# Softmax probabilities turned by an on-chip transfer into the place of their low part, with the weights of the context products read at a step of eight elements

## The diff under test

The scratch in DRAM and the tile pt_raw go. Four transfers per chunk move the transposed probabilities from probs straight into pt_lo, once the context products of the tile before have read that chunk. ScalarE rounds pt_hi out of pt_lo, and GpSimd subtracts pt_hi from pt_lo in place, both in the order of memory. Within a chunk the index of the key group (m, eight of them) is now the innermost, so the transpose writes with a step of eight elements, and the weights of one product are 128 elements at a step of eight. The keys of k are put into the matching order by the activation that writes k, which reads PSUM and writes the tile in a permuted order. The queries are loaded, rounded and split one tile earlier than before, and a copy of scores waits for the move of a chunk where it waited for its store.

```diff
--- before.py
+++ after.py
@@ -143,9 +143,9 @@
         probs = sb("probs", [P, NCH + 1, CHUNK])
 
 
-        pt_raw = sb("pt_raw", [P, 2, NQ, KT, QUAD])
-        pt_lo = sb("pt_lo", [P, NCH, KT, P], F32R)
-        pt_hi = sb("pt_hi", [P, NCH, KT, P], F32R)
+        pt_lo = sb("pt_lo", [P, NCH, NQ, QUAD * KT], F32R)
+        pt_hi = sb("pt_hi", [P, NCH, NQ, QUAD * KT], F32R)
+        sb("clear_of_projection", [P, 2 * BLK * NO])
         ct_hi = sb("ct_hi", [P, NO, BLK], F32R)
         ct_lo = sb("ct_lo", [P, NO, BLK], F32R)
         ctx_part = sb("ctx_part", [P, TC])
@@ -155,9 +155,6 @@
         y_out = sb("y_out", [P, 2, BLK])
 
         q_dram = nc.dram_tensor("q_scratch", (BATCH, NO, P, HW), F32, kind="Internal").ap()
-
-
-        probs_dram = nc.dram_tensor("probs_scratch", (2, NCH, NQ, P, KT * QUAD), F32, kind="Internal").ap()
 
 
 
...
@@ -285,10 +281,7 @@
             def pt_low(t, chunks):
                 for c in chunks:
                     pool.wait_ge(pt_hi_done, t * NCH + c + 1)
-                    nc.gpsimd.tensor_tensor(pt_lo[:, c].rearrange("p m (a j) -> p m a j", a=NQ),
-                                            pt_raw[:, c % 2].rearrange("p a m j -> p m a j"),
-                                            pt_hi[:, c].bitcast(F32).rearrange("p m (a j) -> p m a j", a=NQ),
-                                            ALU.subtract)\
+                    nc.gpsimd.tensor_tensor(pt_lo[:, c], pt_lo[:, c].bitcast(F32), pt_hi[:, c].bitcast(F32), ALU.subtract)\
                         .then_inc(pt_split, 1)
 
             def step(b, blk, i):
@@ -407,32 +400,25 @@
                 sp.dma_start(x_res[:, c % 2], x[1:][bass.ds(b, 1), c, :, bass.ds(blk * BLK, BLK)]
                              .rearrange("b p n -> p (b n)")).then_inc(piece_in[c % 2], 16)
 
-            def store_turned(t, parity, c):
+            def move_turned(t, c):
                 sp.wait_ge(turned, START + t * NCH + c + 1)
-                sp.dma_start(probs_dram[parity, c].rearrange("r p f -> p r f"),
-                             probs[:, c].rearrange("p (r f) -> p r f", r=NQ)).then_inc(turn_stored[c], 16)
-
-            def load_turned(t, parity, c):
-                sp.wait_ge(pt_split, START + t * NCH + c - 1)
                 sp.sem_inc(raw_free, 1)
-                sp.wait_ge(turn_stored[c], START + t * 16 + 16)
-                for r in range(NQ):
-                    sp.dma_start(pt_raw[r * QUAD:(r + 1) * QUAD, c % 2].rearrange("i a m j -> i a (m j)"),
-                                 probs_dram[parity, c, r].rearrange("(a i) f -> i a f", i=QUAD))\
+                sp.wait_ge(pv_done, START + t * NCH - NCH + c + 1)
+                for a in range(NQ):
+
+                    sp.dma_start(pt_lo[:, c, a].bitcast(F32),
+                                 probs[a * QUAD:(a + 1) * QUAD, c].rearrange("j (r f) -> j r f", r=NQ))\
                         .then_inc(pt_in[c], 16)
 
-            def turn_tile(t, parity, outs):
-
-                store_turned(t, parity, 0)
-                store_turned(t, parity, 1)
-                store_turned(t, parity, 2)
-                load_turned(t, parity, 0)
+            def turn_tile(t, queries, outs):
+
+                move_turned(t, 0)
+                queries()
+                move_turned(t, 1)
                 outs(0)
-                store_turned(t, parity, 3)
-                load_turned(t, parity, 1)
                 outs(1)
-                load_turned(t, parity, 2)
-                load_turned(t, parity, 3)
+                move_turned(t, 2)
+                move_turned(t, 3)
                 outs(2)
                 outs(3)
 
@@ -460,11 +446,10 @@
                         sp.sem_inc(res_free, 1)
                     load_res(b, blk, 0)
                     load_res(b, blk, 1)
-                if not last or i < TPB - 2:
-                    sp.wait_ge(q_split, t0 + i + 1)
-                    load_q(b, blk * TPB + i + 2, i % 2)
-                if not last or i < TPB - 1:
-                    turn_tile(t0 + i + 1, (i + 1) % 2, lambda co: None)
+                if not last:
+                    turn_tile(t0 + i + 1, lambda: load_q(b, blk * TPB + i + 3, (i + 1) % 2), lambda co: None)
+                elif i < TPB - 1:
+                    turn_tile(t0 + i + 1, lambda: None, lambda co: None)
                 if last and more_images and i == TPB - 2:
                     sp.wait_ge(scores_copied, START + (b + 1) * (NT * NJ))
                     load_block(b + 1, 0)
@@ -473,9 +458,7 @@
             def step_project(b, blk):
 
                 t0 = (b * NBLK + blk) * TPB + TPB
-                sp.wait_ge(q_split, t0 + 1)
-                load_q(b, blk * TPB + TPB + 2, 0)
-                turn_tile(t0 + 1, 1, lambda co: store_out(b, blk, co))
+                turn_tile(t0 + 1, lambda: load_q(b, blk * TPB + TPB + 3, 1), lambda co: store_out(b, blk, co))
 
             def last_block(b, more_images):
                 blk = NBLK - 1
...
@@ -587,8 +570,12 @@
                 act.wait_ge(q_stored, START + b * (16 * NO * NBLK) + 16 * NO * NBLK)
                 act.wait_ge(k_split, START + results(b, n, 0))
                 for oc in range(NO):
-                    relu(NO + oc, k2_ready, k2_out, results(b, n, oc) + 1, aff[:, KG2 + oc:KG2 + oc + 1],
-                         aff[:, KB2 + oc:KB2 + oc + 1])
+
+                    act.wait_ge(k2_ready, results(b, n, oc) + 1)
+                    nc.scalar.activation(lin[:, NO + oc].rearrange("p (m r j) -> p m j r", r=NQ, j=QUAD),
+                                         ps[:, NO + oc].rearrange("p (m j r) -> p m j r", r=NQ, j=QUAD), ACT.Relu,
+                                         bias=aff[:, KB2 + oc:KB2 + oc + 1], scale=aff[:, KG2 + oc:KG2 + oc + 1])\
+                        .then_inc(k2_out, 1)
 
             def global_exp(b, pair, chunks):
 
@@ -627,10 +614,9 @@
                                      accum_out=row_sums[:, parity, c:c + 1]).then_inc(probs_ready, 1)
 
             def pt_high(t, c):
-                act.wait_ge(pt_in[c], t * (16 * NQ) + 16 * NQ)
+                act.wait_ge(pt_in[c], START + t * (16 * NQ) + 16 * NQ)
                 act.wait_ge(pv_done, START + t * NCH - NCH + c + 1)
-                nc.scalar.copy(pt_hi[:, c].rearrange("p m (a j) -> p m a j", a=NQ),
-                               pt_raw[:, c % 2].rearrange("p a m j -> p m a j")).then_inc(pt_hi_done, 1)
+                nc.scalar.copy(pt_hi[:, c], pt_lo[:, c].bitcast(F32)).then_inc(pt_hi_done, 1)
 
             def ctx_part_out(t, parity):
                 act.wait_ge(pv_done, START + t * NCH + NCH)
@@ -661,12 +647,13 @@
                     ct_high(t - 1, g * NC, i - 1)
                 for c in range(NCH):
                     exponential(t + 1, (i + 1) % 2, c)
-                if not last or i < TPB - 2:
-                    q_high(i % 2, g * (TPB // 2) + i // 2 + 1, t * NJ + NJ)
                 pt_high(t + 1, 0)
+                pt_high(t + 1, 1)
                 ctx_part_out(t, i % 2)
-                for c in range(1, NCH):
-                    pt_high(t + 1, c)
+                pt_high(t + 1, 2)
+                if not last:
+                    q_high((i + 1) % 2, g * (TPB // 2) + (i + 3) // 2, (t + 2) * NJ)
+                pt_high(t + 1, 3)
 
             def step_project(b, blk):
 
@@ -675,16 +662,16 @@
                 ct_high(t - 1, (g - 1) * NC, TPB - 1)
                 for c in range(NCH):
                     exponential(t + 1, 1, c)
-                q_high(0, g * (TPB // 2) + 1, t * NJ + NJ)
                 project_out(g - 1, 0)
                 project_out(g - 1, 1)
                 pt_high(t + 1, 0)
                 pt_high(t + 1, 1)
                 ctx_part_out(t, 0)
+                pt_high(t + 1, 2)
                 project_out(g - 1, 2)
-                pt_high(t + 1, 2)
+                q_high(1, g * (TPB // 2) + 1, (t + 2) * NJ)
+                pt_high(t + 1, 3)
                 project_out(g - 1, 3)
-                pt_high(t + 1, 3)
 
             def last_step(b, more_images):
                 g = b * NBLK + NBLK - 1
@@ -740,6 +727,8 @@
                     exponential(b * NT, 0, c)
                 for c in range(NCH):
                     pt_high(b * NT, c)
+                    if c == 1:
+                        q_high(0, b * (NT // 2) + 1, b * (NJ * NT) + NJ)
                 step(b, 0, 0, first=True)
                 with act.Fori(0, NBLK - 1) as blk:
                     for i in range(1, TPB):
@@ -832,10 +821,12 @@
                     pe.wait_ge(ctx_ready, START + t + 1 - RING_CTX)
                 pe.wait_ge(pt_split, START + t * NCH + c + 1)
                 bank = ps[:, CTX_BANK + parity]
+                hi = pt_hi[:, c].rearrange("p a (j m) -> p m (a j)", m=KT)
+                lo = pt_lo[:, c].rearrange("p a (j m) -> p m (a j)", m=KT)
                 for k in range(KT):
                     m = c * KT + k
-                    nc.tensor.matmul(bank, pt_hi[:, c, k], v_hl[:, m], start=(m == 0), stop=False)
```

(20 more changed lines are left out.)

## What the kernel has to compute

```python
xf = gn(x).reshape(b, c, n)                                  # b=2, c=512, n=4096
g_vec = mean(softmax(xf, axis=2) * xf, axis=2)
kv_in = concatenate([broadcast(g_vec), xf], axis=1)
q = proj(proj(xf, q_w1), q_w2)                               # 1x1 conv, affine, relu; tc=256 channels
k = proj(proj(kv_in, k_w1), k_w2)
v = proj(kv_in, v_w)
sim = einsum('bcn,bcm->bnm', q, k) * tc ** -0.5
ctx = einsum('bnm,bcm->bcn', softmax(sim, axis=-1), v)
out = x + proj(ctx, o_w)
```

## Baseline

| | |
|---|---|
| time, median of 3 runs (lowest to highest) | 2125.31 us (2123.05 to 2131.66) |
| profiled execution: time, span | 2121.05 us, 2119.2 us |
| granted TensorE clock, mean | 0.979 of full speed |
| PE busy | 1939.4 us, 92% |
| PEld busy | 1624.2 us, 77% |
| DVE busy | 1177.5 us, 56% |
| ACT busy | 876.2 us, 41% |
| POOL busy | 891.7 us, 42% |
| DMA, mean over the span | 173 GB/s |
| HBM read, written | 206.97 MB, 159.38 MB |

### Profiler output for the unedited kernel

The page is one execution under the profiler, slowest core; times in us unless marked ns, Lnnn a source line. Parts: engine busy times, 40 slices in busy tenths (PEclk is TensorE's granted clock), DMA queues, the critical chain, the costliest instruction groups (busy, mean ns, idle before and its releaser), DMA issues.

```text
span 2119.2 us, 31328 instructions
## 1 busy us (share of the span) xinstructions
PE 1939.4 (92%) x9656; PEld 1624.2 (77%) x9656; DVE 1177.5 (56%) x2244; ACT 876.2 (41%) x1283; POOL 891.7 (42%) x516
## 2 busy tenths in 40 slices
PE   1789989999999999999888998899999999999996
PEld 1678877878787878788667787778788878778785
DVE  7976646555555555554559666454444544454541
ACT  1653334434443444334447433344344444434442
POOL 0336433434444444444444552344444444434443
PEclk9899999999999999999989999999999999999998
DMA  6122156767676767676772232656676676667664
GB/s 226 40 70 69 55 174 193 215 202 212 194 208 197 208 180 221 198 218 201 208 256 78 80 94 74 173 177 204 196 206 201 184 203 186 198 198 208 187 199 134
DMA packets 358315, 366.98 MB, mean 173 GB/s; under 512 B 25601, under 2 KB 324865, under 8 KB 358273
## 3 DMA queue, kind: packets, MB, share of 16 engines
q1 hardware_dynamic: 358272, 366.46, 57.6%
HBM read 206.97 MB, written 159.38 MB: 173 GB/s over the span
## 4 chain that ended last, share of the span: by engine, by line
issue 43%; POOL 26%; PE 13%; DMA 6%; ACT 4%; SPq 3%; DVE 3%; POOLq 1%; ACTq 0%; DVEq 0%
POOL pt_lo L288 22%; PE ps L770 13%; DMA pt_raw<-probs_scratch 4%; SPq L420 3%; POOL y_out L246 2%; ACT probs L625 2%; DVE probs L1100 1%; POOL h_lo L263 1%; POOL w_lo L282 1%; DMA x_img<-in_x_dram 1%; ACT pt_hi L632 1%; ACT y_out L652 0%; SPq L355 0%; DMA w_raw<-in_w_proj_dram 0%; DVE max_part L1298 0%
## 5 line engine op out<-in xcount | busy, mean ns | idle before, releaser
L288 POOL TENSOR_TENSOR pt_lo<-pt_raw,pt_hi 128x1024 fp32r<-128x1024 f32 x256 | 613.5, 2396 | 878.8 <-ACT pt_hi L632 878.8
L837 PE MATMUL ps<-v_hl,pt_hi 128*128 128x512 f32 x2048 | 737.0, 402 | 27.3 <-POOL pt_lo L288 27.0
L632 ACT CAST pt_hi<-pt_raw 128x1024 fp32r<-128x1024 f32 x256 | 268.7, 1050 | 927.4 <-DMA pt_raw<-probs_scratch 922.6
L1089 DVE TENSOR_SCALAR_CACHE_REDUCE probs<-ps 128x512 f32<-128x512 f32 x512 | 353.1, 691 | 417.1 <-PE ps L770 409.0
L838 PE MATMUL ps<-v_hl,pt_lo 128*128 128x256 f32 x2048 | 576.8, 282 | 0.0
L837 PEld LDWEIGHTS ps<-v_hl,pt_hi 128*128 128x128 f32 x2048 | 387.3, 189 | 123.1 <-issue 20.5
L770 PE MATMUL ps<-k_hi,q_hi 128*128 128x512 f32 x1024 | 406.3, 397 | 51.4 <-DVE q_lo L1132 44.4
L770 PE MATMUL ps<-k_hi,q_lo 128*128 128x512 f32 x1024 | 402.6, 393 | 0.0
L770 PE MATMUL ps<-k_lo,q_hi 128*128 128x512 f32 x1024 | 402.2, 393 | 0.0
L838 PEld LDWEIGHTS ps<-v_hl,pt_lo 128*128 128x128 f32 x2048 | 389.9, 190 | 0.6
L1100 DVE STREAM_TRANSPOSE probs<-probs 128x1024 f32<-128x1024 f32 x256 | 318.9, 1246 | 83.2 <-ACT probs L625 63.0
(11 more groups left out here) (128 smaller groups left out, 2117.2 us busy)
## 6 DMA issues: line engine op xcount, KB each, us to landing
probs_scratch<-probs SPq DMA_DIRECT2D x256, 512.0 KB, 3.7
pt_raw<-probs_scratch SPq DMA_DIRECT2D x1024, 128.0 KB, 3.5
x_res<-in_x_dram SPq DMA_DIRECT2D x96, 256.0 KB, 3.4
x_img<-in_x_dram SPq DMA_DIRECT2D x16, 1024.0 KB, 11.9
out_dram<-y_out SPq DMA_DIRECT2D x64, 256.0 KB, 2.6
x_blk<-in_x_dram SPq DMA_DIRECT2D x28, 512.0 KB, 3.8
q_scratch<-lin SPq DMA_DIRECT2D x32, 256.0 KB, 2.0
q_raw<-q_scratch SPq DMA_DIRECT2D x64, 128.0 KB, 2.9
```

Source lines behind the costliest of these rows:

```text
L288: nc.gpsimd.tensor_tensor(pt_lo[:, c].rearrange("p m (a j) -> p m a j", a=NQ), pt_raw[:, c % 2].rearrange("p a m j -> p m a j"), pt_hi[:, ...
L632: nc.scalar.copy(pt_hi[:, c].rearrange("p m (a j) -> p m a j", a=NQ), pt_raw[:, c % 2].rearrange("p a m j -> p m a j")).then_inc(pt_hi_don ...
L837: nc.tensor.matmul(bank, pt_hi[:, c, k], v_hl[:, m], start=(m == 0), stop=False)
L1089: nc.vector.tensor_scalar(score_cols(j), ps[:, S_BANK + j % RING_S], SCALE, None, ALU.mult, ALU.max, accum_out=blk_max[:, j:j + 1]).then_i ...
```

## Expected

TensorE, busy for 92% of the span, was taken as the limit. From 2125 us, 40 us for earlier queries and 8 us for shorter first turns came off and 3 us for waiting copies was added: 2080 us, range 2055 to 2220.

## On the chip

New time over old: 1.078, so slower.

The changed kernel took 2293.98 us (median of 4 runs, 2289.69 to 2295.08) against 2127.11 us for the kernel before: a ratio of 1.078, 95% interval 1.0753 to 1.0808, so slower by 7.8%. The profiled execution has a span of 2287.9 us against 2119.2 us, 168.7 us more.

What follows compares the result with a forecast made beforehand.

Steps and rivals of the forecast that it cites:

- queries that are ready earlier: TensorE's wait for q_lo ahead of the scores: queries prepared a tile earlier take off about 40 of 44 us.
- shorter first turn of each image: TensorE's wait for pt_lo ahead of the context products: without the hop through DRAM, about 8 us go over two images.
- copies that wait for the moves: Copies of the next tile's scores may overwrite a probs chunk only after its move: 3 us added.
- the price of the stepped weight load: Context weight loads on TensorE at a step of 32 bytes: held hidden, costing nothing, at about two in three.
- the other side: Stepped context weight loads take twice as long: 0.11 us per short slot, 2048 slots, 225 us, ending near 2305 us.
- The transpose was allowed to grow: VectorE's transpose in attention (1246 ns) may lengthen with its scattered write; nothing charged, the engine being idle for much of the stage.

## Review

### Why the prediction of a faster kernel was wrong

The cause of the measured outcome is the weight load. A load of 128 weights at a step of eight float32 elements takes 327 to 340 ns in the records instead of 190, and the pair of context products (512 columns with the high part, 256 with the low) takes 0.485 us instead of 0.353. Over 2048 pairs that is some 270 us on the engine that was the limit. With this step alone put into the kernel before, and nothing else of the change, the time was 2292.96 us in one run, against 2293.98 us for the whole change; with the weights of the changed kernel read contiguously it was 2061.67 us.

The forecast was 2080 us, in a range of 2055 to 2220: 40 us off the 2125 us for queries that are ready earlier, 8 us for a shorter first turn of each image, 3 us added for copies that wait for the moves, and nothing for the stepped weight loads.

- *The step that failed: the price of the stepped weight load was put at nothing, because the load was held to be hidden, at two chances in three.* It was the wrong side of a question that the forecast had stated and priced. The forecast had itself read the 0.12 us behind the 256-column product as hardly any room, and no row of the kernel before showed a stepped load to set against that. Nor did its range, up to 2220 us, reach the 2305 us that it gave for the other side.
- *The size of the price.* The forecast gave 0.11 us for each pair, 225 us, and 2305 us in all. The short slot did grow by 0.11 us (0.118 to 0.230 us); the long one grew by 0.02 us as well, so the pair by 0.132 us, some 270 us. That 2305 us lies so close to the measured 2294 us is partly luck: the price was some 45 us too small, and the gains that were left to stand beside it, 45 us in sum, were less than the 73 us of idle time that TensorE lost.
- *Which load is paid.* Mostly the one in the short slot. With the high part contiguous and the low part still at a step of eight the kernel took 2067.83 us: a low load of 320 ns lies behind a 512-column product and costs next to nothing.
- *Where the price sets in.* With a step of two elements loads took 195 to 197 ns and the kernel 2063.44 us, with a step of four 310 to 335 ns and 2261.05 us. The Trainium skill, "SBUF — State Buffer", in the note on cachelines of its section "Door 1: The DMA port swizzle", has lines of 16 bytes that need at least two hits each; the jump between 8 and 16 bytes agrees with that. The same note allows a step of 4 fp32 as free; the 2261.05 us say otherwise for weight loads, and the measurement decides.
- *Early queries were to take off 40 us, the shorter first turn 8 us.* The waits did go (44.4 us for q_lo and 27.0 us for pt_lo, none after). But a wait that goes from an engine is worth nothing when the same engine's own work grows to cover it: with the stepped weights in the kernel before, these waits fell to 0.5 and 2.8 us without early queries or direct moves. In the profiled executions TensorE's idle time (span less busy) fell from 179.8 to 106.9 us, its busy time grew from 1939.4 to 2181.0 us, and the net is 168.7 us. The 242 us of busy time are less than the 270 us by which the pairs grew; that gap was not taken apart. For the same reason the rest of the change shows no gain here (2293.98 against 2292.96 us).
- *The size of that gain, where it can show.* It was taken too small. With contiguous weights and contiguous transposes, which doesn't give the right result, the changed kernel took 2025.76 us, 102 us under the 2127.4 us of the kernel before beside it, where 45 us were forecast. The wait for q_lo went whole (44.4 us, 40 forecast), that for pt_lo fell from 27.0 to 1.9 us (8 forecast) and that for ct_lo, on which nothing was forecast, from 9.0 to 1.8 us. In the profiled executions, 94 us apart, idle time of PE fell from 179.8 to 109.3 us, 70 us of it; the rest lies in shorter records of busy time (1939.4 to 1916.0 us), with the mean granted clock at 0.984 instead of 0.979, and was not taken apart further.
- *3 us were charged for copies of scores that wait for the moves.* In the changed kernel TensorE's wait for these copies grew from 6.9 to 16.1 us. With contiguous weights it was 30.9 us, and 14.8 us when the transposes wrote contiguously too: the charge was too small by some 5 us even then.
- *The transpose was allowed to grow, as its engine is idle for much of the stage.* It grew, from 1246 to 2166 ns. In the changed kernel this cost nothing that can be seen, since TensorE was never idle between 300 and 900 us. With contiguous weights it cost 36 us (2061.67 against 2025.76 us): in one step of each kernel, the first transpose ended later and the first move was issued 1.0 us later (2.45 instead of 1.42 us after the transposes began), the twelve transfers after it took 8.0 us to issue either way, and TensorE then waited for the copies of scores. That the serial issue of the moves carries the delay on is argued from its share of the last chain, 17% against 2%, and was not tested by itself. Idle time of an engine in the mean did not make its latency free.

### What to carry to other kernels

Look at the spacing of weight loads before changing how they are read. In this kernel loads behind a product of 256 columns followed at 0.12 us and a stepped one needed 0.23 us, while behind a product of 512 columns, with 0.24 us, a stepped load cost next to nothing. Steps of four and of eight float32 elements were paid for on TensorE, a step of two was not; put a step where it can be hidden, on the operand behind the longer product, or on an engine that has time in that very stretch. The layout of the fastest kernel here would give the right products if each load took four runs of 32 weights; that was not run, and nothing here says what such a load takes. And count a removed wait only if the limiting engine's own work stays as it was.

### What the runs showed of the hardware that was not expected

- The jump in a load's length lies between a step of two and of four float32 elements (197 to 335 ns), while eight adds little (340 ns).
- ScalarE's activation that writes k in permuted order took 1320 ns for 128x512 in the changed kernel, where those that write in order took 770 ns.
- VectorE's subtraction that gives q_lo took 426 ns (median) at the end of a step in the kernel before, and 2186 ns in the mean in the changed kernel with contiguous weights, where it falls together with GpSimd's subtraction for pt_lo. In the timeline of that kernel both end almost together:

```profile
912.38 2.39 POOL L284 TENSOR_TENSOR pt_lo<-pt_lo,pt_hi 128x1024 fp32r<-128x1024 f32 x1 [0.32 <-ACT pt_hi L619]
```

```profile
912.64 2.42 DVE L1123 TENSOR_TENSOR q_lo<-q_raw,q_hi 128x256 fp32r<-128x256 f32 x1 [1.40 <-ACT q_hi L606]
```

GpSimd's ends at 914.77 us, VectorE's at 915.06, 0.29 us later: it looks held for as long as the other ran. The Trainium skill, "SBUF — State Buffer", section "SBUF: two separate sides", says that a VectorE instruction with two inputs in SBUF and a GpSimd instruction that reads SBUF share a port pair, which the first to start holds for its whole length while the other is blocked; this trace agrees, with 2.42 us instead of 0.43. A run that separates the two was not made.
